# A fused attention and convolution layer: the sum of taps kept in PSUM, one tile of scores instead of two, and a ring of four tiles for masks and probabilities

## The edit

- `dw`, VectorE's sum of 11 taps, moves from SBUF to two PSUM banks. `ps` shrinks from four banks to two, so there is one tile of scores.
- Masks are loaded into a ring of four SBUF tiles `tile_sb`. VectorE's masked scores overwrite the mask there, and ScalarE's exponential overwrites them. A mask is loaded when the transposes of the tile four before are done.
- The scores of tile i now wait for VectorE's masking of tile i-1; before, for ScalarE's exponential of tile i-2.
- GpSimd no longer adds `dw` (13 adds in a step instead of 14). `output_sum` on VectorE has two additions instead of one.
- The transposed values go through `pt` instead of half of `ps`. The output projection uses the four banks of `ps` and `dw` in turn.

```diff
-        mask_sb = sb("mask_sb", [P, NMASK, L], fp32)
+        tile_sb = sb("tile_sb", [P, NTILE, L], fp32)
-        prob = sb("prob", [P, NPROB, L], fp32)
-        dw = sb("dw", [P, L], fp32)
-        ps = pb("ps", [P, 2, 2, HALF], fp32)
+        ps = pb("ps", [P, 2, HALF], fp32)
+        dw = pb("dw", [P, 2, HALF], fp32)
...
-                    sp.wait_ge(s_min, t * NQ + max(i - NMASK + 1, 0) + FREE)
-                    sp.dma_start(mask_sb[:, i % NMASK, :], mask[j * 2 + i % 2, i // 2]).then_inc(s_mask[i % NMASK], 16)
+                    sp.wait_ge(s_t, t * NQ + (i - NTILE + 1) + FREE_T)
+                    sp.dma_start(tile_sb[:, i % NTILE, :], mask[j * 2 + i % 2, i // 2]).then_inc(s_mask[i % NTILE], 16)
...
-                for k in range(1, POOL_TAPS + 1):
+                for k in range(1, POOL_TAPS):
...
                     nc.gpsimd.tensor_tensor(dw_all[:], tap[:, 0] if k == 1 else dw_all[:],
-                                            dw[:] if k == DW_AT else tap[:, n % 2], ALU.add).then_inc(s_add, 1)
+                                            tap[:, k % 2], ALU.add).then_inc(s_add, 1)
...
-                        act.wait_ge(s_t, t * NQ + max(i - NPROB + 1, 0) + FREE)
-                        nc.scalar.activation(prob[:, i % NPROB, :], ps[:, i % 2].rearrange("p a n -> p (a n)"), ACT.Exp, scale=-1.0,
+                        nc.scalar.activation(tile_sb[:, i % NTILE, :], tile_sb[:, i % NTILE, :], ACT.Exp, scale=-1.0,
                                              bias=neg_max[:, i:i + 1], accum_out=rowsum[:, i:i + 1]).then_inc(s_exp, 1)
...
-                        mm = nc.tensor.transpose(ps[:, 1, h, k * P:(k + 1) * P],
+                        mm = nc.tensor.transpose(pt[:, h, k * P:(k + 1) * P],
...
-                    if i >= 2:
-                        pe.wait_ge(s_exp, t * NQ + (i - 1) + FREE)
+                    pe.wait_ge(s_min, t * NQ + i + FREE)
                     for s, k_part in enumerate((k_hihi, k_lolo)):
                         for n in range(2):
-                            mm = nc.tensor.matmul(ps[:, i % 2, n, :], q_stack[:, h, q * P:(q + 1) * P],
+                            mm = nc.tensor.matmul(ps[:, n, :], q_stack[:, h, q * P:(q + 1) * P],
...
-                            dve.wait_ge(s_add, t * POOL_TAPS + FREE)
+                            dve.wait_ge(s_ota, t + FREE)
+                            if first:
+                                dve.wait_ge(s_oev, b * 2 * NT + FREE_OEV)
...
                     dve.wait_ge(s_att, p * NG + NG + FREE)
-                    dve.wait_ge(s_add, (p + 1) * POOL_TAPS + FREE)
-                    nc.vector.tensor_tensor(dw_all[:], attended_of(k), dw_all[:], ALU.add).then_inc(s_ota, 1)
+                    dve.wait_ge(s_dw, (p + 1) * DVE_TAPS)
+                    flat = dw[:].rearrange("p a n -> p (a n)")
+                    nc.vector.tensor_tensor(flat, attended_of(k), flat, ALU.add).then_inc(s_osum, 1)
+                    dve.wait_ge(s_osum, p + 1)
+                    dve.wait_ge(s_add, (p + 1) * ADDS + FREE)
+                    nc.vector.tensor_tensor(dw_all[:], dw_all[:], flat, ALU.add).then_inc(s_ota, 1)
...
-                        nc.vector.tensor_tensor_reduce(out=ps[:, i % 2].rearrange("p a n -> p (a n)"),
-                                                       in0=ps[:, i % 2].rearrange("p a n -> p (a n)"),
-                                                       in1=mask_sb[:, i % NMASK, :], scale=-1.0, scalar=BIG, op0=ALU.add,
+                        nc.vector.tensor_tensor_reduce(out=tile_sb[:, i % NTILE, :],
+                                                       in0=ps[:].rearrange("p a n -> p (a n)"),
+                                                       in1=tile_sb[:, i % NTILE, :], scale=-1.0, scalar=BIG, op0=ALU.add,
```

More of the change, by code:

```diff
@@ L34 @@
 DVE_TAPS = TAPS - POOL_TAPS
-DW_AT = POOL_TAPS
 LAG = 2
@@ L38 @@
 GQ = 2 * P
-NPROB = 2
-NMASK = 2
+NTILE = 4
+FREE_T = NTILE
+ADDS = POOL_TAPS - 1
 SLOTS = NQ + LAG + 1
@@ L379, in main @@
         g.tmp = [x_res[:].rearrange("p a n -> p (a n)"), out_sb[:].rearrange("p a n -> p (a n)")]
+        output_bank = lambda a: (ps if a % 4 < 2 else dw)[:, a % 2, :]
         attended_of = lambda k: o_split[:, k].rearrange("p r l -> p (r l)").bitcast(fp32)
         s_ready = sem("s_ready")
-        s_mask = [sem(f"s_mask{n}") for n in range(NMASK)]
+        s_mask = [sem(f"s_mask{n}") for n in range(NTILE)]
         s_wkq = sem("s_wkq")
@@ L416, in main @@
         s_add = sem("s_add")
+        s_osum = sem("s_osum")
         s_ota = sem("s_ota")
@@ L584, in step @@
                             rotate_sin(t + 1, n)
[L585 to L589, removed]
+                    pool.wait_ge(s_mul, t * POOL_TAPS + (k + 1))
                     if k == 1:
@@ L592, in step @@
                     else:
-                        pool.wait_ge(s_add, t * POOL_TAPS + (k - 1) + FREE)
+                        pool.wait_ge(s_add, t * ADDS + (k - 1) + FREE)
                     nc.gpsimd.tensor_tensor(dw_all[:], tap[:, 0] if k == 1 else dw_all[:],
-                                            dw[:] if k == DW_AT else tap[:, n % 2], ALU.add).then_inc(s_add, 1)
+                                            tap[:, k % 2], ALU.add).then_inc(s_add, 1)
             def after(b):
@@ L624, in value_out @@
                 act.wait_ge(s_pv, p * NG + FREE)
-                nc.scalar.activation(v_nat[:, 0:4], ps[:, 1, 0, :].rearrange("p (k h c) -> p k h c", k=4, h=2),
+                nc.scalar.activation(v_nat[:, 0:4], pt[:, 0, :].rearrange("p (k h c) -> p k h c", k=4, h=2),
                                      ACT.Copy).then_inc(s_vev, 1)
@@ L645, in turned_out @@
                 def turned_out(i):
-                    act.wait_ge(s_t, t * NQ + (i + 1) + FREE)
+                    act.wait_ge(s_t, t * NQ + (i + 1) + FREE_T)
                     if i % NG == 0:
@@ L661, in tap_products @@
                         act.wait_ge(s_vpad, t + 1)
-                    act.wait_ge(s_add, t * POOL_TAPS + (max(k - 2, 1) if k > 1 else 0) + FREE)
+                    act.wait_ge(s_add, t * ADDS + (max(k - 2, 1) if k > 1 else 0) + FREE)
                     nc.scalar.activation(tap[:, k % 2].rearrange("p (r c) -> p r c", c=SIDE),
@@ L721, in after @@
                     act.wait_ge(s_store[a % 2], b * 16 * NT + 16 * (a // 2) + FREE)
-                    nc.scalar.activation(out_sb[:, a % 2, :], ps[:, (a // 2) % 2, h, :],
+                    nc.scalar.activation(out_sb[:, a % 2, :], output_bank(a),
                                          ACT.Identity, bias=cols[:, m, COL_O:COL_O + 1],
@@ L758, in turn_values @@
                     if not first:
-                        pe.wait_ge(s_exp, p * NQ + FREE)
+                        pe.wait_ge(s_ev, p * NQ + FREE)
                     for k in range(4):
-                        mm = nc.tensor.transpose(ps[:, 1, h, k * P:(k + 1) * P],
+                        mm = nc.tensor.transpose(pt[:, h, k * P:(k + 1) * P],
                                                  v_sb[:, h * HALF + k * P:h * HALF + (k + 1) * P], ident[:])
@@ L794, in transposes @@
                     pe.wait_ge(s_ev, t * NQ + i + FREE)
+                    if i == 0:
+                        pe.wait_ge(s_vev, t * 2 + 2)
                     for k in range(NK):
                         mm = nc.tensor.transpose(pt[:, k // 4, k % 4 * P:(k % 4 + 1) * P],
-                                                 prob[:, i % NPROB, k * P:(k + 1) * P], ident[:])
+                                                 tile_sb[:, i % NTILE, k * P:(k + 1) * P], ident[:])
                     mm.then_inc(s_t, 1)
@@ L853, in outputs @@
                         for s, r in TERMS:
-                            mm = nc.tensor.matmul(ps[:, m % 2, h, :], wo_sb[:, k, s, m * P:(m + 1) * P],
+                            mm = nc.tensor.matmul(output_bank(a), wo_sb[:, k, s, m * P:(m + 1) * P],
                                                   o_split[:, k, r, h * HALF:(h + 1) * HALF],
@@ L861, in after @@
                 pe.wait_ge(s_otlo, b * NT + (NT - 1) + FREE)
+                pe.wait_ge(s_min, (b * NT + NT) * NQ + FREE)
                 for a in range(2):
@@ L866, in after @@
                 for a in range(2 * NT):
-                    if a == 2:
-                        pe.wait_ge(s_vev, b * 2 * NT + 2 * (NT + 1))
                     if a >= 4:
@@ L876, in _ @@
         def _(dve):
-            for free in (s_min, s_res, s_pv, s_t, s_ev, s_ota, s_att, s_exp, s_othi, s_otlo, s_add, s_rscr, *s_store):
+            for free in (s_min, s_res, s_pv, s_ev, s_ota, s_att, s_exp, s_othi, s_otlo, s_add, s_rscr, *s_store):
                 dve.sem_inc(free, FREE)
             dve.sem_inc(s_oev, FREE_OEV)
+            dve.sem_inc(s_t, FREE_T)
             nc.vector.memset(v_pad[:], 0.0).then_inc(s_ready, 1)
@@ L903, in value_out @@
                 dve.wait_ge(s_pv, p * NG + FREE)
```

(15 more changed lines are left out.)

## The program it belongs to

```python
x_n  = group_norm(x)                              # 32 groups
q, k, v = x_n @ wq.T + bq, (x_n @ wk.T + bk) / 8, x_n @ wv.T + bv
lepe = depthwise_conv_5x5(v, lepe_w) + lepe_b     # 25 taps per channel
qr, kr = q * cos + rot(q) * sin, k * cos + rot(k) * sin
attn = softmax(qr @ kr.T + mask)                  # per head, 1024 x 1024
out  = x + (attn @ v + lepe) @ wo.T + bo
```

## The kernel as it stood

| what | value |
|---|---|
| time, median of 3 (lowest to highest) | 3984.81 us (3977.31 to 3985.07) |
| profiled execution: its own time, its span | 3983.83 us, 3982.0 us |
| PE, PEld busy | 3784.1 us (95%), 2157.0 us (54%) |
| DVE busy | 3044.6 us (76%) |
| ACT busy | 2905.2 us (73%) |
| POOL busy | 2335.1 us (59%) |
| mean granted clock of TensorE | 0.993 |
| DMA, mean | 180 GB/s |

### Its profile

The page is one execution under the profiler, slowest core; times in us unless marked ns, Lnnn a source line. Parts: engine busy times, 40 slices in busy tenths (PEclk is TensorE's granted clock), DMA queues, the critical chain, the costliest instruction groups (busy, mean ns, idle before and its releaser), DMA issues.

```text
span 3982.0 us, 73477 instructions
## 1 busy us (share of the span) xinstructions
PE 3784.1 (95%) x23408; PEld 2157.0 (54%) x23408; DVE 3044.6 (76%) x3445; ACT 2905.2 (73%) x3799; POOL 2335.1 (59%) x868
## 2 busy tenths in 40 slices
PE   3999999999999999999999999999999999999999
PEld 1555555555455555555545555555555555555554
DVE  4788847988489884888848888488865888668884
ACT  3787847877488884878748887588766887568884
POOL 1576636766266672767727676366744666446663
PEclk9999999999999999999999999999999999999999
DMA  7655546555555555555555554555546555465554
GB/s 280 212 184 167 176 156 205 183 178 167 177 191 186 166 174 182 179 189 172 165 186 174 181 174 150 203 187 185 166 149 202 180 182 167 150 213 184 175 169 139
DMA packets 268444, 717.26 MB, mean 180 GB/s; under 512 B 39616, under 2 KB 76736, under 8 KB 263872
## 3 DMA queue, kind: packets, MB, share of 16 engines
q1 hardware_dynamic: 254272, 687.87, 52.6%
q10 hardware_dynamic: 13824, 25.17, 1.7%
HBM read 549.55 MB, written 34.90 MB: 147 GB/s over the span
## 4 chain that ended last, share of the span: by engine, by line
PE 39%; issue 29%; POOL 18%; DVE 5%; ACT 4%; DMA 1%; SPq 1%; POOLq 0%; DVEq 0%; ACTq 0%
POOL dw_all L594 16%; PE pj L749 11%; PE pv L808 8%; PE pt L796 7%; PE ps L788 7%; PE ps L854 5%; ACT prob L683 1%; DVE dw L935 1%; POOL o_split L573 1%; DVE ps L982 1%; POOL kq_swap L559 1%; DMA mask_sb<-mask_in 1%; ACT tap L664 1%; ACT p_turned L649 1%; PE ps L761 1%
## 5 line engine op out<-in xcount | busy, mean ns | idle before, releaser
L594 POOL TENSOR_TENSOR dw_all<-dw_all,tap 128x1024 f32<-128x1024 f32 x576 | 1607.2, 2790 | 644.9 <-ACT tap L664 625.4
L749 PE MATMUL pj<-x,w_sb 128*128 128x512 f16 x5292 | 1278.8, 380 | 62.5 <-DMA w_sb<-w_scr 41.1
L982 DVE CUSTOM_DVE_ANT_0 ps<-ps,mask_sb 128x1024 f32<-128x1024 f32 x768 | 943.4, 1229 | 464.6 <-PE ps L788 240.1
L683 ACT ACTIVATE prob<-ps,neg_max 128x1024 f32<-128x1024 f32 x768 | 856.3, 1115 | 267.8 <-DVE neg_max L982 264.7
L935 DVE SCALAR_TENSOR_TENSOR dw<-v_pad,dw_cols,dw 128x1024 f32<-128x1024 f32 x480 | 986.7, 2056 | 3.1
L649 ACT ACTIVATE p_turned<-pt 128x1024 f32<-128x1024 f32 x768 | 785.9, 1023 | 207.4 <-PE pt L796 204.7
L808 PE MATMUL pv<-p_turned,v_nat 128*64 128x256 f32 x6144 | 790.0, 395 | 68.4 <-DVE o_split L960 54.5
L749 PEld LDWEIGHTS pj<-x,w_sb 128*128 128x128 f16 x5292 | 485.7, 98 | 675.3 <-issue 174.0
L796 PE MATMUL pt<-ident,prob 128*128 128x128 f32 x6144 | 801.4, 273 | 22.2 <-ACT p_turned L649 19.9
L796 PEld LDWEIGHTS pt<-ident,prob 128*128 128x128 f32 x6144 | 709.8, 141 | 195.5 <-issue 73.5
L664 ACT ACTIVATE tap<-v_pad,dw_cols 128x1024 f32<-128x1024 f32 x672 | 789.0, 1174 | 0.0
(11 more groups left out here) (83 smaller groups left out, 2396.5 us busy)
## 6 DMA issues: line engine op xcount, KB each, us to landing
mask_sb<-mask_in SPq DMA_DIRECT2D x768, 512.0 KB, 3.6
kq_swap<-kq SPq DMA_DIRECT2D x196, 256.0 KB, 2.4
w_sb<-w_scr SPq DMA_DIRECT2D x50, 768.0 KB, 4.4
x<-xt_in SPq DMA_DIRECT2D x18, 1536.0 KB, 10.0
k_hihi<-kq_swap SPq DMA_DIRECT2D x196, 128.0 KB, 2.4
k_lolo<-kq_swap SPq DMA_DIRECT2D x196, 128.0 KB, 2.4
q_stack<-kq_swap SPq DMA_DIRECT2D x196, 128.0 KB, 2.4
x_res<-xt_in SPq DMA_DIRECT2D x96, 256.0 KB, 2.9
```

The lines of the kernel that those rows point to most:

```text
L594: nc.gpsimd.tensor_tensor(dw_all[:], tap[:, 0] if k == 1 else dw_all[:], dw[:] if k == DW_AT else tap[:, n % 2], ALU.add).then_inc(s_add, 1)
L683: nc.scalar.activation(prob[:, i % NPROB, :], ps[:, i % 2].rearrange("p a n -> p (a n)"), ACT.Exp, scale=-1.0, bias=neg_max[:, i:i + 1], a ...
L749: mm = nc.tensor.matmul(pj[:], w_sb[:, n, k, s, :], g.xn[buf][:, k, m, h * HALF:(h + 1) * HALF], start=(y == 0), stop=(y == PER - 1))
L982: nc.vector.tensor_tensor_reduce(out=ps[:, i % 2].rearrange("p a n -> p (a n)"), in0=ps[:, i % 2].rearrange("p a n -> p (a n)"), in1=mask_ ...
```

## A guess before measuring

The prediction took TensorE, busy 95% of the span, to bound the kernel, so only its stalls could be won. From 3985 us it took off 70 us of waits and added 12 us for the single tile: 3927 us, range 3885 to 3980.

## On the chip

The changed kernel takes 3941.62 us (median, 3940.75 to 3945.06), the kernel before on the same chip 3982.76 us (3977.31 to 3985.07): 41 us less, a ratio of 0.99 with a 95% interval of 0.9883 to 0.9917. It is 1% faster; the forecast was 3927 us.

What follows compares the result with a forecast made beforehand.

Steps and rivals of the forecast that it cites:

- TensorE bounds the kernel, so only its stalls can be won: Whole kernel: TensorE is busy 95% of the span, its slots without a gap in a plain step; only stalls can shrink.
- A tap of 1.25 us and 385 us less work on VectorE, by interference with GpSimd: VectorE's 480 taps: with `dw` in PSUM each falls from 2056 ns to about 1.25 us, about 8 us less per step.
- a reading of two means: VectorE: taps average 2056 ns, masking with one PSUM operand 1229 ns; the difference was read as GpSimd interference over SBUF.
- The waits that VectorE and ScalarE cause add up to 95 us: TensorE's waits for these two engines: 54.5 + 19.9 + 13.9 + 7.0 = 95 us, taken as what can be won.
- The 54.5 us for the attended values vanish, and half of the other waits, 70 us in all: TensorE's 24 waits for scaled attended values nearly all go, plus about half of the other 41 us: about 70 us.
- A new stall of 12 us from the single tile, with slot 1 as the tight place: Scores i+1 need masking i; slot 1's `output_sum` grows about 1.2 us; 10 us over 48 steps, a few in "last".
- The ring has that mask earlier: Slot 1: masking 2 had waited for its mask; with it loaded earlier, masking ends near 1224.5, just before the next scores.
- The sum, 3927 us: Whole kernel: 3985 - 70 + 12 = 3927 us, range 3885 to 3980; chance of faster 0.78.
- The strongest way to a slower kernel: Masking 0.5 us late in three slots of each of 48 steps: 72 us new stalls, about 4030 us; slower 0.15.

## Review

### Why the prediction was right in the sign, and what it sized wrongly

**What made the kernel faster is that VectorE's taps are no longer held up while GpSimd reads SBUF.** With their sum in PSUM a tap takes 1284 instead of 2056 ns. With the taps alone put back into SBUF, all else changed, the kernel took 3995.9 us instead of 3941.6, 14 us more than before the change. So all of the 41 us, and more, hang on this part. The rest of the change is not a loss by itself: with the taps in SBUF and two tiles of scores it took 3965.8 us, 16 us less than before. It is the single tile, which the taps in PSUM make necessary, that costs.

- *TensorE bounds the kernel, so only its stalls can be won:* right. TensorE was busy for 3784 of 3982 us and is for 3770 of 3940 us; VectorE's 377 us less work came through as 41 us.
- *A tap of 1.25 us and 385 us less work on VectorE, by interference with GpSimd:* right, 1.28 us and 377 us. The cause was a reading of two means then, and is shown now: with GpSimd's additions cut short in the kernel before, taps in SBUF had a median of 1.28 us.
- *The waits that VectorE and ScalarE cause add up to 95 us:* too few. The sum left out 19.7 us of waits for ScalarE's copies of `kq` and 6.8 us for its exponential; with them it is 121.8 us.
- *The 54.5 us for the attended values vanish, and half of the other waits, 70 us in all:* the 54.5 us went, but the term was too small. Waits of these kinds fell by 99.5 us. Behind 12 of the waits for the attended values TensorE had also run at half clock (32 matmuls took up to 6.64 us instead of 3.67), which cost about 21 us more and went with them. Together this is 120 us. The forecast gave the clock nothing.
- *A new stall of 12 us from the single tile, with slot 1 as the tight place:* this is the step that failed most. Slot 1 of the plain steps was as forecast; those steps got no longer (69.33 to 69.28 us), in spite of the second addition. But TensorE waits 72.5 us for the masking, and its slow matmuls behind seven of these waits cost about 12.6 us. Those seven, of 3.8 to 6.0 us and 34.5 us in all, stand between the images, where the forecast did not look; seen by the distance between steps the kernel lost 29 us net there. The other 38 us are short waits in "first", "norm", "split" and "last". For the "last" steps a few us were allowed; they have 15.3 us.
- *"The ring has that mask earlier", counted as a help only:* the early loads made the waits between images long. At the four starts of an image that are no jump back of the loop, four masks of 512 KB and weights of 384 KB ahead of or beside the last stores stretched ScalarE's wait for a store from 4.0-4.4 us to 7.0-8.1 us, and the first masking stands behind ScalarE's copy. At the three jumps back VectorE's idle time of unshown cause grew from 2.9-3.5 us to 5.7-6.1 us. With masks 2 and 3 of an image's first step held back, and by that the weights behind them, the kernel took 3913.8 us, 28 us less. About 19 us of this are TensorE's waits, and 7 us are its clock, which had fallen to half after them.
- *The sum, 3927 us:* 15 us too low, and nearer than its terms deserve. 70 - 12 = 58 us were forecast. By rows about 120 us were gained and 85 us lost; by the distances between steps 72 - 29 - 1 = 42 us remain. The gain was mis-sized by 50 us and the loss by 73 us, and that the two errors all but cancel is luck.

The strongest way to a slower kernel, three late maskings of 0.5 us in every step, did not come: the plain steps have none. The "last" steps do have three, of 0.5, 0.9 and 0.5 us, in all eight images. The single tile was still not free. With the taps in SBUF, going from two tiles to one cost 30 us (3965.8 to 3995.9), about two thirds of it between the images.

### What to carry to other kernels

When VectorE and GpSimd both work from SBUF at the same time, look at the spread of one instruction's duration: 1.27 to 3.43 us for the same work was one engine standing still for the other, and one operand moved to PSUM ended it. Count the slow matmuls behind a wait of TensorE besides the wait: here they added 21 us to 45 us. When a buffer is taken away from the engine that bounds the kernel, look for the place where its supplier comes latest, which is here the seam between two images and not the densest slot. And a deeper prefetch ring sends its whole depth at once when a stage begins; if something urgent uses the DMA engines then, hold the later loads back.

### What the runs showed of the hardware beyond this

- The first tap, one source times a scalar, took 794 ns on average with its output in SBUF and 1283 ns with it in PSUM (48 x 0.49 = 23 us of VectorE's time).
- The idle time of VectorE at the jump back of the outer loop, with no releaser in the profile, goes with the traffic: 2.9 to 3.5 us before, 5.7 to 6.1 us with four masks issued at once, 2.8 to 4.1 us with two held back. A fetch of instructions could explain it, as the profile lists DMA queues of the kind "instruction" (2.80 and 1.42 MB over the changed kernel); no run here shows it.
- The copy of 30 columns at the start of a step took 663 ns on average before and 1.04 us in one place where GpSimd was adding; after the change it took 184 ns on average.
